# Masks of the first three score pairs of chunks 1 to 3 put on by VectorE through PSUM banks 6 and 7, with two places for their int8 masks

## The chip, the cores and the metric

One core of one Trainium2 chip. The metric is device microseconds of one execution, the median of the runs shown.

## The reference, cut to what matters

Two graph layers on 4096 nodes with 128 channels, each added to its input and followed by a layer norm. The first is a spectral filter with the matrix `adj`; the second is attention over all nodes, masked by `adj`:

```python
x = _layernorm(x + _L0_gnn_ref(x, evals, adj, t))   # adj.T @ x, scaled, adj @ that
Wh = x @ W
e = leaky_relu((Wh @ a[:d])[:, None] + (Wh @ a[d:])[None, :], 0.2)
e = where((adj > 0) | eye(N), e, -9e15)
x = _layernorm(x + softmax(e, axis=1) @ Wh)
```

## The kernel before, in words

The kernel streams `adj` twice for the filter (until about 519 us of the span) and meanwhile writes int8 masks of it to memory (`mask_dram`, one block of 256 KB for each pair of key tiles and chunk of queries). The attention follows. Its work is cut into four chunks of 1024 queries (`c` = 0 to 3) and 32 tiles of 128 keys (`t`), two tiles to a pair (`j` = 0 to 15). A score tile is 128 keys by 1024 queries in fp32, in SBUF (`score_tile(t)`, in `work` or `late_rows`; all 32 stand at once and are used again by the next chunk). One tile goes through these steps:

- **lift**: the leaky score minus a shift. VectorE's form (L1128, one instruction at L1140) does it at once from `slope_src`, a column of `slope_dst` and the shift, which lies in PSUM banks 4 and 5. GpSimd's form (L520, L524) needs ScalarE to `bend` the tile first (L931, L938) and the shift copied to SBUF (`keep_shift`, L1173). `POOL_TILES` says which tiles are GpSimd's: 3, 16, 16 and 12 of the 32 in chunks 0 to 3.
- **mask**: `add_mask(c, j)` (L527, L531): GpSimd issues an accumulating DMA that reads the int8 block and adds it to the pair's two fp32 tiles, 1 MB in SBUF.
- **exponent**: ScalarE (L925, L928), tile by tile in order, behind the pair's mask add.
- **attend**: TensorE (L744, L758), tile by tile in order, accumulates `values` times the tile in PSUM, bank 0 and 1 (2 and 3 for some). Four matmul records belong to a tile. A tile's place is free for the next chunk when it is through.

Beside this VectorE makes the shift of the next chunk: it takes the least over all keys of mask plus score, an int8 block at a time (`take_nearest`, L1179; two instructions for a pair, `take_both`). 4 pairs are taken in chunk 0, 12 in chunk 1 and 12 in chunk 2, at the tile steps of `LATE_STEPS`; each take reads the one before. TensorE then transposes the result (`turn_nearest`, L688, L699, at tile 16), VectorE finds the least (`find_least`, L1144), TensorE spreads it (`spread_least`, L703, L708, at tile 19), VectorE makes the shift (`make_shift`, L1166) and keeps it, and the next chunk's lifts may begin. TensorE waits at tile 16 of chunks 1 and 2 for the takes, and for the rows of the groups of the chunk before (`finish_attention`, L1238: L1242, L1248, statistics), since all of them share PSUM banks 6 and 7 (`ROWS_BANK`, `PROJ_BANK`).

The first 24 tiles of chunk 0 use an early shift, so their sum is scaled (`scale_first_sum`, L1301, which also counts `factor_used`) and added to the rest (`join_sums`, L1255, L1261, when chunk 0 is through). TensorE's first product of chunk 1 waits for `factor_used`, since it writes the banks that `scale_first_sum` reads.

SP's queue issues the int8 blocks of the takes (`load_pens`, L393, L403) into eight places, in the order of the takes; a place is loaded again when its take is done. The first load for chunk 1's takes waits for `factor_used`, since its place lies over `first_sum`. Places 5 and 6, over the first 4 KB of a partition of `nearest`, are not used. The order on each engine is written out by hand:

```python
for c in range(1, CHUNKS):                       # VectorE, L1307
    for t in range(TILES):
        if t not in POOL_TILES[c]: lift(c, t)
        if c == 1 and t == 2: scale_first_sum()
        if c == 1 and t == 6: join_sums()
        ...
        if t in LATE_STEPS.get(c, ()): take_both(n); n += 1
```

Of the kernel before, what the change touches and what calls it, by code (L numbers as in the profile page):

```python
# [35 lines left out]
def build(nc, x, adj, evals, t, W, a, out):  # L36
# [12 lines left out]
    TILES = N // P  # L49
# [23 lines left out]
    JOINED = CHUNKS - 1  # L73
    POOL_TILES = {
        0: (27, 29, 31),
        1: tuple(t for t in range(TILES) if t % 2 == 1),
        2: tuple(t for t in range(TILES) if t % 2 == 1),
        3: tuple(t for t in range(TILES) if t % 5 in (2, 4)),
    }

# [70 lines left out]
    def lifts_by(engine, c, t):  # L151

        there = sum(len(POOL_TILES[b]) for b in range(c)) + sum(e <= t for e in POOL_TILES[c])
        return there if engine == "pool" else c * TILES + t + 1 - there
# [5 lines left out]
    def lows(g, k):  # L160

        return sum(not whole(h, i) for h in range(g + 1) for i in range(TILES if h < g else k + 1))

# [4 lines left out]
    with ExitStack() as ctx:  # L168
# [178 lines left out]
        mask_added = [sem(f"mask_added{j}") for j in range(PAIRS)]  # L347
        probs_ready = sem("probs_ready")
# [7 lines left out]
        def _(sp):  # L356
# [47 lines left out]

            def load_x(g):
                sp.dma_start(x_rows[:, :, :], rows_of_group(x, g)).then_inc(xg_in, 16)
# [42 lines left out]
            for i in range(2):  # L449
                sp.wait_ge(x1_out[i], 16 * GROUPS // 2)  # L450
            load_x1(0)
            for c in range(1, CHUNKS):
                for t in range(TILES):
                    if t in LATE_STEPS.get(c, ()):
                        n = load_many_pens(1)
                    if (c, t) == (1, 12):
                        load_x1(1)
                    if (c, t) == (1, 26):
                        write_rows(0)
                        load_x1(2)  # L460
                    if (c, t) == (2, 2):
                        write_rows(1)
                        load_x1(3)
                    if (c, t) == (2, 26):
                        write_rows(2)
                        load_x1(4)
                    if (c, t) == (3, 2):
                        write_rows(3)
                        load_x1(5)
# [8 lines left out]
        def _(pool):  # L478
# [48 lines left out]
            def add_mask(c, j):  # L527
                pool.wait_ge(lifted_vector, lifts_by("vector", c, 2 * j + 1))
# [6 lines left out]
            for g in range(GROUPS):  # L535
                for k in range(1, TILES, 2):
# [5 lines left out]
                    if g == GROUPS - 1 and k in EARLY_ADDS:  # L542
                        masks_written(1)
                        add_mask(0, EARLY_ADDS.index(k))
            for c in range(CHUNKS):
                masks_written(2 * c + 1)
                for j in range(len(EARLY_ADDS) if c == 0 else 0, PAIRS):
                    for t in range(0 if j == 0 else 2 * j + 2, min(2 * j + 4, TILES)):
                        if t in POOL_TILES[c]:
                            lift(c, t)  # L550
                    add_mask(c, j)
# [8 lines left out]
        def _(pe):  # L560
# [202 lines left out]
            def turn_attended(i):  # L763
                pe.wait_ge(shift_made, 2 + i // 2 + (1 if i // 2 < 3 else 0))
                if i % 2 == 1:
                    pe.wait_ge(rows_taken, i)
# [43 lines left out]
        def _(act):  # L810
# [114 lines left out]
            def exponent(c, t):  # L925

                act.wait_ge(mask_added[t // 2], 16 * (c + 1))
# [91 lines left out]
        def _(dve):  # L1019
# [108 lines left out]
            def lift(c, t):  # L1128
# [5 lines left out]
                else:  # L1134
# [4 lines left out]
                dve.wait_ge(shift_made, 1 if early else c + 2)  # L1139
                nc.vector.scalar_tensor_tensor(  # L1140
                    halves(score_tile(t)), halves(slope_src[:, c * CHUNK:(c + 1) * CHUNK]), slope_dst[:, t:t + 1],
# [141 lines left out]
            lifts(22, 23)  # L1283
            dve.wait_ge(sumT_ready, GROUPS)
# [3 lines left out]
            lifts(24, 25)  # L1288
            take_both(n + 2)
# [3 lines left out]
            lifts(26, 28)  # L1293
# [5 lines left out]
            keep_shift(1)  # L1299

# [6 lines left out]
            for c in range(1, CHUNKS):  # L1307
                finish = iter(())
                for t in range(TILES):
                    if t not in POOL_TILES[c]:  # L1310
                        lift(c, t)
                    if c == 1 and t == 2:
# [55 lines left out]
```

## Time and profile before

| | |
|---|---|
| median of 3 runs | 799.46 us (799.23 to 799.52) |
| profiled execution | 800.43 us |
| its span | 797.7 us |
| TensorE, VectorE, ScalarE, GpSimd busy in the span | 95%, 80%, 75%, 53% |
| DMA, attention stage (519 to 797 us), mean | 267 GB/s, 81.3% of 16 engines by the accumulating adds |

The span runs from the first to the last instruction; the rest of the execution's time lies around it. Durations below are of this one execution. A busy share is a mean over stages with different limits, so the stage has to be read by itself: the attention begins near 519 us, chunk 1's products at 583.83, chunk 2's at 665.51, chunk 3's at 730.23. In a timeline row the bracket tells how long the engine stood idle before the row and who released it; "xN" are merged instructions of one line.

### The profile page before, as it was taken

What the parts mean: (1) busy time and instruction counts of PE and PEld (TensorE: products, weight loads), DVE (VectorE), ACT (ScalarE), POOL (GpSimd) and SP (SyncE); (2) the same over time, 40 slices, a digit from 0 to 9 for tenths busy, and PEclk for the clock granted to TensorE, in tenths of its full rate; (3) what the DMA queues carried; (4) which work ended last, traced back from release to release, by engine and by line L of the source; (5) the groups of instructions that cost most, each with busy time, mean ns of one, the idle gap of its engine ahead of it and who ended that gap; (6) DMA issues with size and microseconds to landing.
All of it is one profiled execution on the core that took longest, in us unless ns stands there. A gap on an engine that the chain in (4) does not pass through costs nothing. (4 is left out here: it accounts for less than half of the span.)

```text
span 797.7 us, 10824 instructions
## 1 busy us (share of the span) xinstructions
PE 756.7 (95%) x3358; PEld 518.9 (65%) x3358; DVE 639.7 (80%) x879; ACT 601.1 (75%) x886; POOL 419.0 (53%) x296
## 2 busy tenths in 40 slices
PE   7999999999999999999999999999998598899995
PEld 5788888888888888888877656544443253354442
DVE  5999999998775776789889779899669988979703
ACT  6788888886878787777777756859976777888582
POOL 1000000003676676777877757831955879679901
PEclk9999999999999999999999999999999889989998
DMA  8999999996889898998979995997999999999993
GB/s 339 417 416 415 416 417 416 417 412 248 277 270 323 286 309 285 318 304 276 355 271 326 322 319 175 295 256 206 267 301 280 277 303 295 292 293 287 286 286 88
DMA packets 100517, 246.05 MB, mean 308 GB/s; under 512 B 5843, under 2 KB 59253, under 8 KB 84213
## 3 DMA queue, kind: packets, MB, share of 16 engines
q1 hardware_dynamic: 90912, 178.28, 61.6%
q0 software_dynamic: 9216, 67.11, 30.8%
q8 instruction: 22, 0.36, 0.2%
q14 instruction: 27, 0.21, 0.1%
q10 hardware_dynamic: 340, 0.08, 0.1%
HBM read 174.15 MB, written 20.97 MB: 245 GB/s over the span
## 5 line engine op out<-in xcount | busy, mean ns | idle before, releaser
L501 POOL TENSOR_SCALAR mask<-adjT_high 128x512 int8<-128x512 f32 x96 | 157.4, 1642 | 248.1 <-ACT adjT_high L956 247.9
L1035 DVE TENSOR_TENSOR adjT_low<-ps,adjT_high 128x512 fp32r<-128x512 f32 x192 | 128.7, 686 | 52.6 <-ACT adjT_high L956 51.7
L1035 DVE TENSOR_TENSOR split_low<-work,split_high 128x1024 fp32r<-128x1024 f32 (+1 forms) x129 | 155.8, 1216 | 16.0 <-ACT split_high L837 4.6
L727 PEld LDWEIGHTS ps<-ident,work 128*128 128x128 f32 x1024 | 126.6, 140 | 52.3 <-issue 30.1
L837 ACT ACTIVATE split_high<-work 128x1024 fp32r<-128x1024 f32 x127 | 133.7, 1061 | 32.6 <-PE ps L578 23.1
L727 PE MATMUL ps<-ident,work 128*128 128x128 f32 x1024 | 152.9, 272 | 0.0
L956 ACT ACTIVATE adjT_high<-ps 128x512 fp32r<-128x512 f32 x192 | 113.1, 597 | 49.1 <-PE ps L727 44.1
L758 PE MATMUL ps<-work,values 128*128 128x512 f32 x256 | 115.1, 601 | 5.5 <-ACT work L928 5.5
L758 PE MATMUL ps<-late_rows,values 128*128 128x512 f32 x256 | 116.4, 611 | 2.7 <-ACT late_rows L928 2.7
L578 PE MATMUL ps<-split_high,adjT_high 128*128 128x512 f32 x256 | 100.2, 391 | 4.9 <-DVE split_low L1035 4.9
L578 PE MATMUL ps<-split_high,adjT_low 128*128 128x512 f32 x256 | 99.7, 389 | 0.0
L578 PE MATMUL ps<-split_low,adjT_high 128*128 128x512 f32 x256 | 99.6, 389 | 0.0
L623 PE MATMUL ps<-adjT_high,split_high 128*128 128x512 f32 x192 | 91.5, 477 | 2.1 <-DVE adjT_low L1035 1.8
L758 PEld LDWEIGHTS ps<-late_rows,values 128*128 128x128 f32 x256 | 49.6, 197 | 64.3 <-issue 58.2
L758 PEld LDWEIGHTS ps<-work,values 128*128 128x128 f32 x256 | 47.9, 192 | 64.3 <-issue 52.5
L928 ACT ACTIVATE work<-work,bias_dst 128x1024 f32<-128x1024 f32 x64 | 70.4, 1142 | 21.8 <-DMA work<-mask_dram 21.8
L928 ACT ACTIVATE late_rows<-late_rows,bias_dst 128x1024 f32<-128x1024 f32 x64 | 70.2, 1137 | 14.0 <-DMA late_rows<-mask_dram 14.0
L524 POOL TENSOR_TENSOR late_rows<-base_rows,late_rows 128x1024 f32<-128x1024 f32 x25 | 71.3, 2934 | 12.3 <-DVE base_rows L1175 12.3
L623 PE MATMUL ps<-adjT_low,split_high 128*128 128x512 f32 x192 | 75.7, 394 | 0.0
L623 PE MATMUL ps<-adjT_high,split_low 128*128 128x512 f32 x192 | 74.9, 390 | 0.0
L501 POOL TENSOR_SCALAR mask<-adjT_whole 128x512 int8<-128x512 f32 x32 | 58.1, 1818 | 24.9 <-ACT adjT_whole L956 24.8
L524 POOL TENSOR_TENSOR work<-base_rows,work 128x1024 f32<-128x1024 f32 x22 | 64.3, 3105 | 9.0 <-DVE base_rows L1175 9.0
(116 smaller groups left out, 1195.3 us busy)
## 6 DMA issues: line engine op xcount, KB each, us to landing
work<-in_adj SPq DMA_DIRECT2D x32, 2048.0 KB, 9.7
work<-in_adj SPq DMA_DIRECT2D x63, 1024.0 KB, 12.9
work<-mask_dram POOLq DMA_DIRECT2D x32, 1024.0 KB, 10.0
late_rows<-mask_dram POOLq DMA_DIRECT2D x32, 1024.0 KB, 10.0
mask_dram<-mask SPq DMA_DIRECT2D x64, 256.0 KB, 3.5
turned_pens<-mask_dram SPq DMA_DIRECT2D x34, 256.0 KB, 4.4
pens<-mask_dram SPq DMA_DIRECT2D x30, 256.0 KB, 5.2
x_rows<-in_x SPq DMA_DIRECT2D x32, 64.0 KB, 10.0
```

The costliest lines, as they stand in the source:

```text
L501: nc.gpsimd.tensor_scalar(mask[:, batch % MASKS, first:first + GW], turned_part(g, k), 0.0, None, ALU.is_le).then_inc(masks_pool, 1)
L524: nc.gpsimd.tensor_tensor(halves(score_tile(t)), base_rows[:, c % 2, :, :], halves(score_tile(t)), ALU.subtract).then_inc(lifted_pool, 1)
L578: mm = nc.tensor.matmul(ps[:, 2 * q + b, :], xs[:, s, :], adjs[:, cols], start=(first and s == 0 and n == 0), stop=(last and s == SLOTS - ...
L623: mm = nc.tensor.matmul(ps[:, 4 + g % 2, :], ys[:, m, :], adjs, start=(m == 0 and n == 0), stop=(m == TILES - 1 and n == 2))
L727: mm = nc.tensor.transpose(ps[:, k % 4, u * P:(u + 1) * P], work[:, s, c:c + P], ident[:, :])
L758: mm = nc.tensor.matmul(ps[:, bank + b, :], values[:, t, :], score_tile(t)[:, b * GW:(b + 1) * GW], start=(t in starts), stop=(t in stops))
L837: nc.scalar.activation(piece_parts(q)[0], work[:, s, q * PIECE:(q + 1) * PIECE], ACT.Copy)\
L928: nc.scalar.activation(score_tile(t), score_tile(t), ACT.Exp, bias=bias_dst[:, t:t + 1], scale=-SCALE)\
L956: nc.scalar.activation(part[:, k % 4, :], ps[:, k % 4, :], ACT.Copy)\
L1035: return nc.vector.tensor_tensor(low, whole, high.bitcast(fp32), ALU.subtract)
```

## The change

Pairs 0, 1 and 2 of chunks 1, 2 and 3 (six tiles each, "hand" tiles) get their mask from VectorE instead of from an accumulating DMA. VectorE lifts such a tile into PSUM banks 6 and 7 and then adds the int8 block, which SP loads into place 5 or 6, writing the masked tile to its place in SBUF. With one pair of banks, each lift waits for the add before it. All six hand tiles are VectorE's; GpSimd's 16 tiles of chunks 1 and 2 now are the odd ones from 7 on and 14, 20, 26, and in chunk 3 it has 10. In chunk 1 VectorE lifts five own tiles first (6, 8, 10, 12, 16), in chunks 2 and 3 two (6, 8), then the hand tiles, then the rest. `scale_first_sum` moves from tile step 2 to step 5, behind the hand tiles. In chunk 0's tail a take pair moves ahead of `make_shift`, and tile 26 is lifted ahead of the next take pair. GpSimd issues chunk 0's adds, and the first one of chunk 1, ahead of the lifts of the next pair. SP loads the first two hand blocks ahead of the loop, the others at the steps of `HAND_STEPS`, each when the block before in its place is used.

```diff
+    HAND_PAIRS = {0: (), 1: tuple(range(3)), 2: tuple(range(3)), 3: tuple(range(3))}
+    HAND_TILES = 2 * 3
     POOL_TILES = {
         0: (27, 29, 31),
-        1: tuple(t for t in range(TILES) if t % 2 == 1),
-        2: tuple(t for t in range(TILES) if t % 2 == 1),
-        3: tuple(t for t in range(TILES) if t % 5 in (2, 4)),
+        1: tuple(t for t in range(HAND_TILES, TILES) if t % 2 == 1 or t in (14, 20, 26)),
+        2: tuple(t for t in range(HAND_TILES, TILES) if t % 2 == 1 or t in (14, 20, 26)),
+        3: tuple(t for t in range(HAND_TILES, TILES) if t % 5 in (2, 4)),
     }
+    VECTOR_AHEAD = {0: 0, 1: 5, 2: 2, 3: 2}
+    VECTOR_ORDER = {}
+    for c in range(CHUNKS):
+        hand = [2 * j + i for j in HAND_PAIRS[c] for i in range(2)]
+        own_tiles = [t for t in range(TILES) if t not in POOL_TILES[c] and t not in hand]
+        ahead = VECTOR_AHEAD[c]
+        VECTOR_ORDER[c] = own_tiles[:ahead] + hand + own_tiles[ahead:]
...
+    HANDS = [(c, j) for c in range(CHUNKS) for j in HAND_PAIRS[c]]
+    HAND_PLACES = (5, 6)
+    HAND_STEPS = {(c - 1, 14 + j) if j < 2 else (c, 3): h for h, (c, j) in enumerate(HANDS) if h > 1}
...
+            def load_hand(h):
+                c, j = HANDS[h]
+                if h < len(HAND_PLACES):
+                    sp.wait_ge(nearest_turned, 2)
+                else:
+                    sp.wait_ge(hand_masked, 2 * (h - len(HAND_PLACES) + 1))
+                sp.dma_start(pen_places[HAND_PLACES[h % 2]], mask_dram[j, c, :, :, :]).then_inc(hand_in[h % 2], 16)
...
             for i in range(2):
                 sp.wait_ge(x1_out[i], 16 * GROUPS // 2)
+            for h in range(2):
+                load_hand(h)
             load_x1(0)
             for c in range(1, CHUNKS):
                 for t in range(TILES):
+                    if (c, t) in HAND_STEPS:
+                        load_hand(HAND_STEPS[c, t])
                     if t in LATE_STEPS.get(c, ()):
...
             def add_mask(c, j):
-                pool.wait_ge(lifted_vector, lifts_by("vector", c, 2 * j + 1))
+                for t in (2 * j, 2 * j + 1):
+                    if t not in POOL_TILES[c]:
+                        pool.wait_ge(lifted_vector, lifts_by("vector", c, t))
...
+            first_add = (1, HAND_TILES // 2)
             for c in range(CHUNKS):
                 masks_written(2 * c + 1)
                 for j in range(len(EARLY_ADDS) if c == 0 else 0, PAIRS):
+                    if c == 0 or (c, j) == first_add:
+                        add_mask(c, j)
                     for t in range(0 if j == 0 else 2 * j + 2, min(2 * j + 4, TILES)):
                         if t in POOL_TILES[c]:
                             lift(c, t)
-                    add_mask(c, j)
+                    if c > 0 and j not in HAND_PAIRS[c] and (c, j) != first_add:
+                        add_mask(c, j)
...
             def turn_attended(i):
                 pe.wait_ge(shift_made, 2 + i // 2 + (1 if i // 2 < 3 else 0))
+                pe.wait_ge(hand_masked, HAND_TILES * min(i // 2 + 1, JOINED))
...
             def exponent(c, t):
-                act.wait_ge(mask_added[t // 2], 16 * (c + 1))
+                if t // 2 in HAND_PAIRS[c]:
+                    act.wait_ge(hand_masked, 2 * HANDS.index((c, t // 2)) + t % 2 + 1)
+                else:
+                    act.wait_ge(mask_added[t // 2], 16 * sum(t // 2 not in HAND_PAIRS[b] for b in range(c + 1)))
...
             def lift(c, t):
...
+                by_hand = t // 2 in HAND_PAIRS[c]
+                if by_hand and (c, t) != (1, 0):
+                    dve.wait_ge(hand_masked, 2 * HANDS.index((c, t // 2)) + t % 2)
                 nc.vector.scalar_tensor_tensor(
-                    halves(score_tile(t)), halves(slope_src[:, c * CHUNK:(c + 1) * CHUNK]), slope_dst[:, t:t + 1],
+                    ps[:, 6:8, :] if by_hand else halves(score_tile(t)),
+                    halves(slope_src[:, c * CHUNK:(c + 1) * CHUNK]), slope_dst[:, t:t + 1],
                     first_shift if early else shift, ALU.min, ALU.add).then_inc(lifted_vector, 1)
...
             lifts(22, 23)
+            take_both(n + 2)
             dve.wait_ge(sumT_ready, GROUPS)
             for b in range(MASKS):
                 dve.wait_ge(mask_out[b], GROUPS * SLOTS // MASKS * 32)
             make_shift(0, 1)
-            lifts(24, 25)
-            take_both(n + 2)
+            lifts(24, 25, 26)
             take_both(n + 3)
             n += len(FIRST_TASKS)
             keep_shift(0)
-            lifts(26, 28)
+            lifts(28)
...
+            def add_pen(c, t):
+                h = HANDS.index((c, t // 2))
+                dve.wait_ge(hand_in[h % 2], 16 * (h // 2 + 1))
+                dve.wait_ge(lifted_vector, lifts_by("vector", c, t))
+                nc.vector.scalar_tensor_tensor(halves(score_tile(t)),
+                                               halves(pen_places[HAND_PLACES[h % 2]][:, t % 2, :]),
+                                               1.0, ps[:, 6:8, :], ALU.mult, ALU.add).then_inc(hand_masked, 1)
...
             for c in range(1, CHUNKS):
                 finish = iter(())
+                lifted = 0
                 for t in range(TILES):
-                    if t not in POOL_TILES[c]:
-                        lift(c, t)
-                    if c == 1 and t == 2:
+                    upto = VECTOR_ORDER[c].index(t) + 1 if t in VECTOR_ORDER[c] else lifted
+                    for tile in VECTOR_ORDER[c][lifted:upto]:
+                        lift(c, tile)
+                        if tile < HAND_TILES:
+                            add_pen(c, tile)
+                    lifted = max(lifted, upto)
+                    if c == 1 and t == HAND_TILES - 1:
                         scale_first_sum()
```

## Rows read from the trace of the kernel before

**Rows 1.** Windows in chunks 1 and 2: busy PE, PEld, DVE, ACT, POOL; clock, DMA share, GB/s

```profile
584.00:649.00 65.00, 51.87 (x128) 24.16 (x128) 59.60 (x79) 45.37 (x55) 39.67 (x27) 0.89 1.00 286
...
663.00:716.00 53.00, 47.75 (x128) 23.01 (x128) 44.37 (x66) 45.77 (x56) 39.15 (x26) 0.94 1.05 293
```

**Rows 2.** TensorE's timeline: start, length, line, operation, records, idle time before

```profile
555.00 1.06 PE L699 MATMUL ps<-ident,nearest 128*128 128x128 f32 x8 [0.80 <-DVE nearest L1192]
...
561.51 22.48 PE L758 MATMUL ps<-late_rows,values 128*128 128x512 f32 x52
...
625.80 1.56 PE L699 MATMUL ps<-ident,nearest 128*128 128x128 f32 x8 [3.17 <-DVE turned L1248]
...
638.16 3.78 PE L708 MATMUL ps<-ident,least 128*128 128x128 f32 x16 [4.43 <-DVE least L1146]
...
698.88 1.94 PE L699 MATMUL ps<-ident,nearest 128*128 128x128 f32 x8 [3.04 <-DVE nearest L1196]
...
781.53 4.74 PE L758 MATMUL ps<-late_rows,values 128*128 128x512 f32 x10 [0.48 <-ACT late_rows L928]
...
788.35 0.63 PE L630 MATMUL ps<-ident,turned 128*128 128x128 f32 x4 [0.78 <-ACT turned L974]
```

**Rows 3.** Waits, 566 to 649 us: us in total, times, longest

```profile
PE ps L758 <- ACT work L928: 3.3, 4, 2.1
...
PE ps L758 <- ACT late_rows L928: 2.2, 1, 2.2
```

**Rows 4.** VectorE's timeline, end of chunk 0 and chunk 1

```profile
565.72 2.46 DVE L1140 SCALAR_TENSOR_TENSOR work<-slope_src,slope_dst,ps 128x1024 f32<-128x1024 f32 x2
570.30 1.23 DVE L1305 TENSOR_TENSOR turned<-ps,turned 128x1024 f32<-128x1024 f32 x1 [2.11 <-PE ps L758]
...
584.03 0.69 DVE L1261 TENSOR_TENSOR sumT<-ps,turned 128x512 f32<-128x512 f32 x1 [10.13 <-PE ps L758]
...
585.59 1.29 DVE L1194 TENSOR_SCALAR ps<-turned_pens,minus_dst 128x1024 f32<-128x1024 int8 x1
...
637.42 0.68 DVE L1146 TENSOR_REDUCE least<-ps 128x4 f32<-128x512 f32 x1
```

**Rows 5.** VectorE's timeline, chunk 2

```profile
645.91 1.27 DVE L1140 SCALAR_TENSOR_TENSOR work<-slope_src,slope_dst,ps 128x1024 f32<-128x1024 f32 x1
...
676.55 0.18 DVE L1242 RECIPROCAL one_over_sum<-ps 128x4 f32<-128x4 f32 x1 [2.75 <-PE ps L630]
...
697.45 1.28 DVE L1196 SCALAR_TENSOR_TENSOR nearest<-pens,minus_dst,ps 128x1024 f32<-128x1024 int8 x1
```

**Rows 6.** VectorE's timeline: four takes in a row, ten lifts in a row

```profile
549.32 5.53 DVE L1192 SCALAR_TENSOR_TENSOR nearest<-pens,minus_dst,nearest 128x1024 f32<-128x1024 int8 x4
...
713.75 12.00 DVE L1140 SCALAR_TENSOR_TENSOR work<-slope_src,slope_dst,ps 128x1024 f32<-128x1024 f32 x10
```

**Rows 7.** Groups by line, 530 to 797 us: count, busy us, mean ns

```profile
L1199 DVE SCALAR_TENSOR_TENSOR ps<-pens,minus_dst,ps 128x1024 f32<-128x1024 int8 x23 | 29.5, 1284 | 1.6
...
L1196 DVE SCALAR_TENSOR_TENSOR nearest<-pens,minus_dst,ps 128x1024 f32<-128x1024 int8 x1 | 1.3, 1280 | 0.1
```

**Rows 8.** SP's timeline: the first two loads for the late takes

```profile
571.61 0.84 SPq L403 DMA_DIRECT2D turned_pens<-mask_dram  x2
```

**Rows 9.** DMA issues at 572, 597 and 613 us: size, us from issue to landing

```profile
pens<-mask_dram SPq DMA_DIRECT2D x2, 256.0 KB, 18.2
turned_pens<-mask_dram SPq DMA_DIRECT2D x1, 256.0 KB, 12.4
...
pens<-mask_dram SPq DMA_DIRECT2D x1, 256.0 KB, 6.0
...
pens<-mask_dram SPq DMA_DIRECT2D x1, 256.0 KB, 2.6
```

**Rows 10.** ScalarE's timeline in chunk 3: exponents of two pairs behind their mask adds

```profile
754.18 2.19 ACT L928 ACTIVATE late_rows<-late_rows,bias_dst 128x1024 f32<-128x1024 f32 x2 [1.45 <-DMA late_rows<-mask_dram]
757.82 2.19 ACT L928 ACTIVATE late_rows<-late_rows,bias_dst 128x1024 f32<-128x1024 f32 x2 [1.45 <-DMA late_rows<-mask_dram]
```

More of the change, by code:

```diff
@@ L151, in lifts_by @@
     def lifts_by(engine, c, t):
-        there = sum(len(POOL_TILES[b]) for b in range(c)) + sum(e <= t for e in POOL_TILES[c])
-        return there if engine == "pool" else c * TILES + t + 1 - there
+        if engine == "pool":
+            return sum(len(POOL_TILES[b]) for b in range(c)) + sum(e <= t for e in POOL_TILES[c])
+        return sum(len(VECTOR_ORDER[b]) for b in range(c)) + VECTOR_ORDER[c].index(t) + 1
     def whole(g, k):
@@ L347, in build @@
         mask_added = [sem(f"mask_added{j}") for j in range(PAIRS)]
+        hand_in = [sem(f"hand_in{i}") for i in range(len(HAND_PLACES))]
+        hand_masked = sem("hand_masked")
         probs_ready = sem("probs_ready")
```

## The prediction

> **What bounds the kernel now.** I read the end first: the chain of waits, then the windows of the attention stage, then each engine's timeline. The profiled execution took 800.43 us, its span 797.7 us with 2.7 us around it; it lies 1.0 us above the median of 799.46 us, so I work with differences and add them to the median. In the windows [rows 1] the DMA engines are full in every chunk, which is what the change relieves; the reader is to see that VectorE is full there too (59.60 of 65 us in chunk 1). Which of them the end hangs on is in TensorE's timeline [rows 2]. From 698.88 us TensorE runs to 788.35 us with two gaps, 0.48 and 0.78 us. So the end is fixed by the moment at which `turn_nearest` of chunk 3 starts, and its releaser is VectorE's last take (L1196). One chunk earlier the two largest gaps have the same releaser: 3.17 us until VectorE's L1248, 4.43 us until its `find_least`. TensorE's waits for ScalarE in chunk 1, which itself waited for mask adds, are five of 3.3 + 2.2 = 5.5 us together [rows 3], ahead of these waits for VectorE, in which they vanish.
>
> So VectorE's list is what counts. It begins chunk 1 at 565.72 us, sits idle 10.13 us before `join_sums` at 584.03 (for chunk 0's last product), starts the takes at 585.59 and ends the last `find_least` at 638.1 [rows 4]. In chunk 2 it runs from 645.91 to the closing take at 697.45 plus 1.28, with one idle time of 2.75 us [rows 5].
>
> **Prices.** Ten lifts in a row take 12.00 us, so independent instructions start 1.19 us apart; four takes, each waiting for the one before, take 5.53 us, so dependent ones start 1.42 us apart [rows 6]. A lift that writes PSUM and the mask add that reads it occur nowhere now. Nearest are the take with PSUM out (1284 ns) and the closing take, int8 and PSUM in, SBUF out (1280 ns) [rows 7], beside 1.27 us of the lift [rows 5]; I take them as equal. Each hand tile is lift, then add, and the next lift waits for that add (one pair of banks): 1.42 + 1.42. Bounds: 1.19 each if the waits cost nothing, 1.42 plus 0.2 if PSUM writes are slower.
>
> The rows give 0.23 us for a wait on the engine's own instruction. The Trainium skill, VectorE: DVE Perf Modes, section The DRAIN you can't avoid, says that a semaphore between two VectorE operations adds nothing; by that the hand tiles would take 1.19 an instruction. This case's rows don't agree (1.42 against 1.19), so I keep the dearer price; the other is a rival.
>
> **Tail of chunk 0.** A take pair moves ahead of `make_shift`, where VectorE waits for TensorE, so the next `turn_nearest`, for which TensorE had stood idle 0.80 us [rows 2], starts earlier by up to that; VectorE's first lift of chunk 1 comes at about 564.9 instead of 565.72. GpSimd issues chunk 0's last adds ahead of its lifts; SP issues two hand loads of some 0.4 us each (two such take 0.84 us [rows 8]). Both lie where nobody waits: GpSimd has 16 lifts in chunks 1 and 2 as before and three adds fewer, ScalarE no more bends.
>
> **Chunk 1.** VectorE lifts five tiles (5.95 us), then twelve hand instructions (11 x 1.42 + 1.19 = 16.8 us), then `scale_first_sum` (1.21): 564.9 + 5.95 + 16.8 + 1.21 = 588.9 us. The third hand load waits for the first pair's masks at about 576.4 (564.9 + 5.95 + 3 x 1.42 + 1.28) and is wanted nine dependent starts into the hand tiles, at 583.6; 6 us of landing fits. Nothing behind it on SP is held, since that waits for `factor_used` anyway. That is the step that costs: `scale_first_sum` was done at 571.5 [rows 4], now 588.9. Two queues stand behind it. TensorE's first product of chunk 1 waits (5.8 us from 583.2, chunk 0's end); this is covered, because TensorE (22.48 us for 13 tiles, 1.73 a tile [rows 2]; 0.9 for two transposed sums) would be through tile 16 near 589 + 17 x 1.73 + 0.9 = 619, somewhat later by the lowered clock that follows a wait (eight transposes took 1.94 us behind 3.04 us of it, 1.06 behind 0.80 [rows 2]), and waits there for VectorE until about 629. If that cover went, it would cost up to 5.8 us. SP's first pen load for the late takes waits for the same count: issued at 571.61 before [rows 8], now at 589.2. Landings in this stage are 2.6 to 18.2 us [rows 9]; with few mask adds open then I take 6.0, the row of 597 us. The first take then starts at 595.2 instead of 585.59.
>
> From there VectorE has less to do: seven lifts stand earlier. Three of them (8, 10, 12) parted two takes and save 0.96 each, four save 1.19: 7.6 us of 638.1 - 585.59 = 52.5. So `find_least` ends at 595.2 + 44.9 = 640.1, **2.0 us later** than before, and with it `spread_least`, the shift, and chunk 2. Landings of 2.6 and 12.4 give -1.4 and +8.4.
>
> **Chunk 2.** Ahead of the closing take VectorE had 12 lifts; now 7 own lifts, 6 hand lifts and 6 adds, so 7 more: 8.3 us. The added dependences (six adds, two lifts straight behind an add, two takes side by side) are 9 x 0.23 = 2.1. The 2.75 us idle at the reciprocal goes away, since VectorE now comes there after TensorE. 8.3 + 2.1 - 2.75 = **7.6 us later**. The sixth hand load stands on SP ahead of the 15th take's load and waits for the first pair of chunk 2, 10.3 us after the first lift (lifts 6, 8, 0, an add, a take pair of 2.61, lift, add); what is behind lands in about 6 to 10 us and is wanted, counted the same way, 21.1 us after that lift: nothing, or up to 3 us with landings as long as 12.4 [rows 9]. Pair 5's add now waits for a lift 33 us into the chunk and comes some 3 us late for tile 10, covered by TensorE's wait behind tile 16 (3.04 + 7.6 us).
>
> **Chunk 3.** VectorE has 22 lifts and 6 adds instead of 20 lifts; its list ends 2 x 1.19 + 16.8 + 14 x 1.19 = 35.9 us after the shift, at 713.75 now [rows 6], instead of 24. TensorE starts 16.5 us after the shift (at 730.23 now) and wants tile 31 at about 70; the rows of group 4, which it waits for behind tile 12 (16.5 + 13 x 1.73 + 0.4 = 39.4), are done at 37.2: nothing. Fewer mask adds don't shorten it: TensorE has no gap to give back, though adds there come 3.64 us apart [rows 10].
>
> **Sum.** 2.0 + 7.6 = 9.6 us: 810.0 against this execution's 800.43, **809.0** against the median. Removed are nine mask adds of 3.64 us of DMA, 33 us, with nine issues: hidden, because VectorE's list ends last in chunks 1 and 2 and TensorE in chunk 3.
>
> **Rivals.** (A) Faster: the full DMA queue is the bound and VectorE keeps up. Then 5.5 + 0.48 + 0.80 = 6.8 us of gaps go: 792.7. For it: DMA share 1.00 to 1.05 and ScalarE's waits for adds [rows 1, 10]. Against: the releasers of 625.80, 638.16 and 698.88 [rows 2]. It decides from the point where the closing take of chunk 2 ends before 698.7. (B) The waits inside hand tiles cost nothing, 1.19 throughout: `scale_first_sum` ends 2.5 us earlier and chunk 2 loses 2.1 less, so 809.0 - 4.6 = 804.4. For it, only that the operands differ from the takes'; against it [rows 6]. (C) The pens come late: four loads issued into a full queue landed after up to 12.4 and 18.2 us [rows 9]. With 12.4 for the first, 6.4 more, and 1.5 for the hand load of chunk 2: 817. Against: few adds are open at 589. (D) No difference: TensorE turns out late by as much for another reason, 799.5; nothing in the rows speaks for it.
>
> **How the numbers follow.** Forecast 0.63, A 0.12, B 0.06, C 0.13, D 0.06. The forecast's own spread from the bounds of the landing is 809.0 - 3.4 to 809.0 + 6.4, 805.6 to 815.4. B (804.4, less 1.4 with early pens) and C widen it to 803 to 817.5, which leaves out A and D, 0.18. A change under 0.2% (1.6 us, about what a measurement of this kernel can tell from none) is D: faster 0.12, same 0.06, slower 0.82.
>
> **What would show it.** In the changed profile: the first L758 of chunk 1 released by `scale_first_sum` near 589; the first take near 595, released by the pen load; `find_least` near 640; dependent hand instructions 1.42 apart; the closing take of chunk 2 some 60 us after that chunk's first lift; TensorE waiting over 10 us behind tile 16 of chunk 2 and without a gap afterwards; fewer ScalarE waits for DMA. Wrong would be a closing take before 699, a gap that moved into chunk 3, or pens that were there when VectorE came.

## The result, and the profile after

The changed kernel takes 812.5 us (median of four, 811.65 to 814.55) beside 799.49 us before: ratio 1.0154, interval 1.0137 to 1.0171, so 13 us slower where 9.6 were forecast. The profiled execution took 812.52 us with a span of 810.1 us, 12.4 more than before. Line numbers have moved: the products of the attention are L793, `turn_nearest` L734, `spread_least` L743, a lift L1182, the mask add of a hand tile (`add_pen`) L1348, takes L1235 to L1242, `find_least` L1189.

TensorE's timeline after, with the columns of [rows 2]:

```profile
554.54 1.06 PE L734 MATMUL ps<-ident,nearest 128*128 128x128 f32 x8 [0.36 <-DVE nearest L1235]
...
588.41 11.89 PE L793 MATMUL ps<-work,values 128*128 128x512 f32 x22 [5.27 <-ACT work L967]
...
629.28 1.63 PE L734 MATMUL ps<-ident,nearest 128*128 128x128 f32 x8 [0.34 <-DVE turned L1291]
...
641.48 3.78 PE L743 MATMUL ps<-ident,least 128*128 128x128 f32 x16 [5.43 <-DVE least L1189]
...
711.35 1.94 PE L734 MATMUL ps<-ident,nearest 128*128 128x128 f32 x8 [5.84 <-DVE nearest L1239]
...
793.18 4.74 PE L793 MATMUL ps<-late_rows,values 128*128 128x512 f32 x10 [0.41 <-ACT late_rows L967]
...
800.00 0.63 PE L665 MATMUL ps<-ident,turned 128*128 128x128 f32 x4 [0.78 <-ACT turned L1013]
```

Against [rows 2], `turn_nearest` at the end of chunk 0 comes 0.5 us earlier, `spread_least` in chunk 1 3.3 us later (641.48 against 638.16), `turn_nearest` in chunk 2 12.5 us later (711.35 against 698.88), and the last row 11.65 later. So all of the loss is there by 711 us. The 0.8 us given back are there before chunk 3: the twelve products behind these transposes take 6.64 us (7.39 before), at a mean granted clock of 0.79 of full speed (0.71 before); the transposes ran at 0.50, the lower level of 1.2 GHz, in both. Chunk 3 adds nothing. The first gap in chunk 1, 5.27 us at 588.41, is put down to ScalarE; the wait that ended there is for `scale_first_sum`, which VectorE finished at 588.27 (next fence), and in experiment e1, which brings that forward, the gap is gone.

VectorE's timeline after, with the columns of [rows 4]:

```profile
564.78 4.85 DVE L1182 SCALAR_TENSOR_TENSOR work<-slope_src,slope_dst,ps 128x1024 f32<-128x1024 f32 x4
...
573.49 1.29 DVE L1182 SCALAR_TENSOR_TENSOR ps<-slope_src,slope_dst,ps 128x1024 f32<-128x1024 f32 x1
574.89 1.22 DVE L1348 SCALAR_TENSOR_TENSOR work<-nearest_pens,ps 128x1024 f32<-128x1024 int8 x1
576.24 1.29 DVE L1182 SCALAR_TENSOR_TENSOR ps<-slope_src,slope_dst,ps 128x1024 f32<-128x1024 f32 x1
...
587.05 1.22 DVE L1356 TENSOR_TENSOR turned<-ps,turned 128x1024 f32<-128x1024 f32 x1
...
595.36 1.29 DVE L1237 TENSOR_SCALAR ps<-turned_pens,minus_dst 128x1024 f32<-128x1024 int8 x1 [5.48 <-DMA turned_pens<-mask_dram]
...
635.17 1.15 DVE L1142 TENSOR_SCALAR minus_mean<-mean_var 128x4 f32<-128x4 f32 x1
...
640.74 0.68 DVE L1189 TENSOR_REDUCE least<-ps 128x4 f32<-128x512 f32 x1
...
649.23 2.46 DVE L1182 SCALAR_TENSOR_TENSOR work<-slope_src,slope_dst,ps 128x1024 f32<-128x1024 f32 x2
...
698.06 1.68 DVE L1142 TENSOR_SCALAR minus_mean<-mean_var 128x4 f32<-128x4 f32 x1
...
704.32 1.29 DVE L1242 SCALAR_TENSOR_TENSOR ps<-pens,minus_dst,ps 128x1024 f32<-128x1024 int8 x1 [0.49 <-DVE ps L1242]
...
709.93 1.28 DVE L1239 SCALAR_TENSOR_TENSOR nearest<-pens,minus_dst,ps 128x1024 f32<-128x1024 int8 x1
```

Read it in order. Lift and add of a hand tile start 1.40 us apart, add and next lift 1.35. `scale_first_sum` (L1356) ends at 588.27; the first take waits 5.48 us for int8 masks (issued at 588.35, landed after 7.0 us) and starts at 595.36; the second reduction ends at 641.42. Chunk 2, from its first lift to the end of the closing take, is 709.93 + 1.28 - 649.23 = 62.0 us long; before it was 697.45 + 1.28 - 645.91 = 52.8 [rows 5]. So chunk 2 loses 9.2 us and chunk 1 3.3. The two rows of L1142 show what was not foreseen: an instruction on 4 columns that takes 1.15 and 1.68 us (at 622.52 the same took 0.16).

The windows after, with the columns of [rows 1]:

```profile
584.00:649.00 65.00, 49.06 (x119) 23.66 (x120) 53.52 (x73) 37.93 (x48) 34.85 (x23) 0.84 0.81 231
663.00:716.00 53.00, 40.07 (x98) 17.83 (x97) 50.48 (x67) 33.06 (x38) 32.97 (x21) 0.94 0.75 218
```

The DMA was relieved, as the change intends: its share falls from 1.00 and 1.05 to 0.81 and 0.75. VectorE, in the second window, rises from 44.37 to 50.48 of 53 us.

### The profile page after: what moved, and what is told of

Read it like the earlier page. It is cut to its first block and busy times, and to the rows that moved or that the text cites. A ratio compares the mean times of both kernels' runs of the same rounds, so it can differ in the third digit from the quotient of the medians.

```text
span 810.1 us, 10862 instructions
## 1 busy us (share of the span) xinstructions
PE 757.8 (94%) x3358; PEld 519.1 (64%) x3358; DVE 666.4 (82%) x899; ACT 598.0 (74%) x884; POOL 404.9 (50%) x285
## 5 line engine op out<-in xcount | busy, mean ns | idle before, releaser
L793 PE MATMUL ps<-work,values 128*128 128x512 f32 x256 | 115.5, 604 | 12.3 <-ACT work L967 12.2
L793 PE MATMUL ps<-late_rows,values 128*128 128x512 f32 x256 | 116.7, 612 | 5.6 <-ACT late_rows L967 5.6
L793 PEld LDWEIGHTS ps<-work,values 128*128 128x128 f32 x256 | 48.2, 193 | 71.4 <-issue 53.3
L793 PEld LDWEIGHTS ps<-late_rows,values 128*128 128x128 f32 x256 | 49.4, 197 | 67.0 <-issue 56.7
L553 POOL TENSOR_TENSOR late_rows<-base_rows,late_rows 128x1024 f32<-128x1024 f32 x29 | 84.9, 3155 | 3.7 <-DVE base_rows L1218 3.7
L967 ACT ACTIVATE work<-work,bias_dst 128x1024 f32<-128x1024 f32 x64 | 69.6, 1139 | 19.4 <-DMA work<-mask_dram 18.5
L967 ACT ACTIVATE late_rows<-late_rows,bias_dst 128x1024 f32<-128x1024 f32 x64 | 71.0, 1137 | 12.3 <-DMA late_rows<-mask_dram 12.3
L562 POOL DMA_DIRECT2D late_rows<-mask_dram x32 | 41.3, 1352 | 49.7 <-DVE late_rows L1182 48.2
```

The costliest lines, as they stand in the source:

```text
L553: nc.gpsimd.tensor_tensor(halves(score_tile(t)), base_rows[:, c % 2, :, :], halves(score_tile(t)), ALU.subtract).then_inc(lifted_pool, 1)
L562: pool.dma_start(score_pair(j), mask_dram[j, c, :, :, :].rearrange("p i n -> p (i n)"), accum_op=ALU.add).then_inc(mask_added[j], 16)
L793: mm = nc.tensor.matmul(ps[:, bank + b, :], values[:, t, :], score_tile(t)[:, b * GW:(b + 1) * GW], start=(t in starts), stop=(t in stops))
L967: nc.scalar.activation(score_tile(t), score_tile(t), ACT.Exp, bias=bias_dst[:, t:t + 1], scale=-SCALE)\
```

## The experiments

Each time stands beside the kernel before on the same chip: 800.23 us for e1 to e4, 799.91 for e5 to e8, 800.22 for e9 to e11. Where two kernels of different sets are compared, it is by their differences to it; the change stands 13.0 us above.

The executions that the traces show do not reach the attention at the same moment: one and the same product of TensorE starts at 552.32 us before the change and 552.31 after it, but at 551.39 in e1, 551.64 in e7, 552.74 in e11 and 553.54 in e10. Where moments of two executions are compared, this offset is taken off.

**Undoing parts of the change (e1, e2, e3).** e1 puts the scaling ahead of the hand tiles:

```diff
                     for tile in VECTOR_ORDER[c][lifted:upto]:
+                        if (c, tile) == (1, 0):
+                            scale_first_sum()
                         lift(c, tile)
...
-                    if c == 1 and t == HAND_TILES - 1:
-                        scale_first_sum()
```

> Changed kernel, with scale_first_sum ahead of chunk 1's hand tiles (behind the five own lifts) and nothing else moved. Theory V (VectorE's in-order list sets chunks 1 and 2): the scaling ends near 572 instead of 588.3, the late takes' first blocks are there when VectorE comes, the first take starts near 590 instead of 595.4, the last find_least of chunk 1 ends near 636 instead of 641.4, and the whole is 5.4 us shorter, 807. Rival D (the full DMA queue sets the pace): no step of the mask adds is moved, so 812.5. Rival P (TensorE's late start of chunk 1 is what cost, not the takes): about 807 too, but with TensorE arriving at the transposes of tile 16 without waiting for VectorE.

806.33 us, ratio 1.0086 (1.0069 to 1.0102). TensorE's timeline of e1:

```profile
634.94 3.78 PE L743 MATMUL ps<-ident,least 128*128 128x128 f32 x16 [5.55 <-DVE least L1189]
...
704.78 1.94 PE L734 MATMUL ps<-ident,nearest 128*128 128x128 f32 x8 [5.69 <-DVE nearest L1239]
```

Both rows stand 6.5 us ahead of those after the change, as does the first take (588.81 against 595.36); 0.9 of it is the offset, so 5.6 are the edit's, where 5.4 were expected. In time e1 is 6.1 us above before, so 6.9 of the 13.0 are back. One moved step, 1.22 us long, costs that, because the load for the takes waits for its count. The edit also ends TensorE's wait of 5.27 us, but that wait was not the cost: from the first take to the end of the second reduction VectorE's list is 46.1 us long in both, without a wait for TensorE, and TensorE still waits 5.55 us for it at `spread_least`. With the scaling moved back, chunk 1 is a gain: `spread_least` comes 2.3 us earlier than before the change, 0.9 of it from the tail of chunk 0.

e2 leaves the hand tiles out of chunk 2 alone, and e3 does both:

```diff
-    HAND_PAIRS = {0: (), 1: tuple(range(3)), 2: tuple(range(3)), 3: tuple(range(3))}
+    HAND_PAIRS = {0: (), 1: tuple(range(3)), 2: (), 3: tuple(range(3))}
...
-        2: tuple(t for t in range(HAND_TILES, TILES) if t % 2 == 1 or t in (14, 20, 26)),
+        2: tuple(t for t in range(TILES) if t % 2 == 1),
...
```

> Changed kernel without hand tiles in chunk 2: its 16 pairs get their masks by accumulating DMA and GpSimd lifts the odd tiles, as before the change. Theory V: VectorE's list from chunk 2's first lift to the closing take is 52.8 us again instead of 62.0, and the whole is about 9 us shorter, 803.5. Rival D: three more mask adds of 3.6 us in a full queue, so not shorter than 812.5 and up to 11 us longer.

805.63 us, ratio 1.0067 (1.0046 to 1.0087): 5.4 us above before, 1.4 more than expected. Its chunk 2 (first lift 650.17, closing take 704.25 + 1.28) is 55.4 us long, not 52.8, with 3.83 us idle at the reciprocal (2.75 before [rows 5]) and 1.0 us of waits for masks.

> Both of the edits: scale_first_sum ahead of the hand tiles of chunk 1, and no hand tiles in chunk 2. Theory V: the two terms add, 812.5 - 5.4 - 9.2 = 798, level with or a little under the kernel before the change (799.5). Rival D: 812 or more, since the adds of chunk 2 come back.

800.61 us, ratio 1.0004 (0.9991 to 1.0017). Alone the two edits give back 6.9 and 13.0 - 5.4 = 7.6, together 12.6: all of the loss but 0.4 us, though 1.9 less than the sum. The 798 expected was missed for the reason seen in e2: chunk 2 is 55.3 us long, with waits of 1.41 and 0.33 us for masks.

**The short instruction that takes over 1 us (e5).** GpSimd's timeline after:

```profile
631.32 4.97 POOL L553 TENSOR_TENSOR late_rows<-base_rows,late_rows 128x1024 f32<-128x1024 f32 x2
...
694.20 5.49 POOL L553 TENSOR_TENSOR late_rows<-base_rows,late_rows 128x1024 f32<-128x1024 f32 x2
```

These lifts end at 636.29 and 699.69; the two long instructions of VectorE end at 636.32 and 699.74. It looks as if they wait until GpSimd's lift is over. e5 makes the same two statistics by another instruction, which leaves out the 1e-5 added to the variance:

```diff
-                nc.vector.tensor_scalar(minus_mean[:, turn % 2, :], mean_var[:, :, 0], -1.0, None, ALU.mult)
-                nc.vector.tensor_scalar(var[:, turn % 2, :], mean_var[:, :, 1], EPS, None, ALU.add)\
+                nc.vector.tensor_reduce(minus_mean[:, turn % 2, :], mean_var[:, :, 0:1], X, ALU.add, negate=True)
+                nc.vector.tensor_reduce(var[:, turn % 2, :], mean_var[:, :, 1:2], X, ALU.add)\
```

> Changed kernel, with the two 4-column statistics steps of VectorE (minus_mean and var, lines 1142 and 1143) made by a reduction over one column instead of a tensor_scalar; this leaves out the 1e-5 that is added to the variance. Theory G (the tensor_scalar form waits for GpSimd, with which it shares something, whenever GpSimd is in the middle of a lift): the 1.15, 1.68, 1.17 and 7.28 us of line 1142 become 0.2 us, VectorE's list is 1.0 us shorter in chunk 1 and 1.5 us in chunk 2, and the whole 2.5 us shorter, 810.0. Rival S (these are waits for a count of another engine, as the order of the statement's waits suggests): the same lengths again, 812.5.

810.7 us, ratio 1.0133 (1.0112 to 1.0153); its interval overlaps that of the change, so the time alone doesn't decide. The trace does. VectorE's timeline of e5:

```profile
635.18 0.15 DVE L1142 TENSOR_REDUCE minus_mean<-mean_var 128x4 f32<-128x4 f32 x1
...
697.01 0.15 DVE L1142 TENSOR_REDUCE minus_mean<-mean_var 128x4 f32<-128x4 f32 x1
...
707.36 1.28 DVE L1239 SCALAR_TENSOR_TENSOR nearest<-pens,minus_dst,ps 128x1024 f32<-128x1024 int8 x1
```

At 635.18 it stands within 0.01 us of the change (635.17). Then each instruction takes 0.15, and the closing take comes 2.57 us earlier (1.03 of it in chunk 1), and the span is 2.3 shorter. So of the 2.9 us by which the closing take came later than forecast (12.5 against 9.6), 2.6 were this wait.

**Is VectorE's list all that counts? (e4, e6, e9, e10, e11)** If it were, filling its 10.13 us of idle time [rows 4] would make the kernel before faster. e4 lifts VectorE's tiles 6 to 22 of chunk 1 there, with nothing of the change:

```diff
                 for t in range(TILES):
-                    if t not in POOL_TILES[c]:
-                        lift(c, t)
+                    early = range(6, 23) if (c, t) == (1, 6) else ()
+                    for tile in early or (() if c == 1 and 6 <= t < 23 else (t,)):
+                        if tile not in POOL_TILES[c]:
+                            lift(c, tile)
```

> Kernel before the change, with one edit: VectorE lifts its tiles 6 to 22 of chunk 1 ahead of join_sums, in the 10 us in which it stood idle; no hand tiles, all mask adds by DMA. Theory V: eight lifts leave the list between the first take and find_least, which ends some 7 us earlier; TensorE's waits at tiles 16 and 19 of chunk 1 shrink by that until TensorE itself binds, so 793 (6.5 us faster than 799.5). Rival D: the same number of mask adds through the same queue, so chunk 1 is no shorter and the time stays at 799.5.

A miss: 809.84 us, ratio 1.0123 (1.0106 to 1.0140), 10 us slower where a gain was expected. VectorE's timeline of e4:

```profile
585.64 1.29 DVE L1194 TENSOR_SCALAR ps<-turned_pens,minus_dst 128x1024 f32<-128x1024 int8 x1
...
616.99 2.71 DVE L1199 SCALAR_TENSOR_TENSOR ps<-turned_pens,minus_dst,ps 128x1024 f32<-128x1024 int8 x2 [16.33 <-DMA turned_pens<-mask_dram]
619.61 0.18 DVE L1242 RECIPROCAL one_over_sum<-ps 128x4 f32<-128x4 f32 x1
```

The takes start on time, now side by side, and the sixth pair waits 16.33 us for its masks. Behind it stand the reciprocal and the rows that it divides, and for these TensorE stands still 11.23 us, to 621.05. SP had issued that load at 591.27, when the second pair's place was free; it landed 25.7 us later. In the kernel before the same load, issued at 592.17, took 7.7. The DMA queues of e4 from 598 to 617 us (packets, MB, time of the packets as a share of the engines):

```profile
q0 software_dynamic: 663, 4.89, 93.3%
q1 hardware_dynamic: 669, 0.58, 11.6%
```

and of the kernel before in the same stretch:

```profile
q0 software_dynamic: 539, 4.01, 77.8%
q1 hardware_dynamic: 783, 1.37, 19.1%
```

The bytes together are nearly the same (5.5 and 5.4 MB). With the tiles lifted early, GpSimd issued its adds 2.9 to 3.2 us apart (585.42 to 597.92), faster than the 3.64 us at which adds land one after the other [rows 10]; before, each waited for a lift between takes, and they went out 3.8 to 7.0 us apart (589.78 to 618.38). So the adds (software queue) had taken the place of the int8 loads (hardware queue). e6 first tried to hold the adds back:

```diff
+                if c == 1 and j > 4:
+                    pool.wait_ge(probs_used, TILES + 2 * j - 7)
                 pool.dma_start(score_pair(j), mask_dram[j, c, :, :, :].rearrange("p i n -> p (i n)"),
```

> Kernel before the change with VectorE's tiles 6 to 22 of chunk 1 lifted ahead of join_sums, as in the run that came out at 809.8, and one wait more: GpSimd issues the mask add of pair j of chunk 1 (from pair 5 on) only when TensorE has used 2j - 7 tiles of that chunk. Theory Q (the early lifts let GpSimd put eleven 1 MB adds into the queue at once, and the takes' blocks landed behind them, 16 us late): paced, the blocks land in 4 to 8 us, no take waits over 2 us, find_least ends near 632 and the whole is 794. Rival R (the lifts ahead themselves cost, for instance through ScalarE's order): 805 to 810 again.

Another miss: 811.96 us, ratio 1.0147 (1.0129 to 1.0165). The adds went out later (the last at 606.50), but the software queue still took 94.8% of the DMA from 598 to 617 us, and the same load, issued at 591.65, again landed after 25.7 us and made VectorE wait 16.32. Held back by TensorE's progress the adds were issued 3.6 to 4.4 us apart, hardly slower than they land; that the queue could not empty for this reason fits, and wasn't tried further. Two things were still mixed: the late masks, and the reciprocal behind them. e9 takes the second away by dividing ahead of the fourth pair; e10 and e11 take the bytes away (three quarters of eleven masks are left out), with e4's order and with the order of before:

```diff
+                    if (c, t) == (1, 10):
+                        for _ in finish_attention(0):
+                            pass
-                    if t == 14 and c < JOINED:
+                    if t == 14 and c == 2:
```

```diff
+                cut = 512 if c == 1 and j > 4 else 2 * CHUNK
-                pool.dma_start(score_pair(j), mask_dram[j, c, :, :, :].rearrange("p i n -> p (i n)"),
+                pool.dma_start(score_pair(j)[:, 0:cut],
+                               mask_dram[j, c, :, :, :].rearrange("p i n -> p (i n)")[:, 0:cut],
```

> The kernel before with VectorE's tiles 6 to 22 of chunk 1 lifted ahead (as in e4_before_ahead, 809.8 us), and the division of chunk 0's first attended half (reciprocal, four row updates, statistics) brought ahead of the fourth pair of nearest masks. In e4 the sixth pair waited 16.33 us for its int8 masks, the reciprocal stood behind it (619.61), and TensorE stood 11.23 us at the turn of the second sums that needs it. Theory B (bytes): the int8 loads share the DMA with mask adds that GpSimd queues as soon as tiles are lifted; the wait of some 16 us stays, VectorE's list is shorter behind it by the 2.9 us that were moved, and the whole time is 805 to 808 us; the gap of TensorE before the second turn is gone all the same. Theory O (order): it was the division behind the late masks that cost the time; with TensorE free, most of the 10 us comes back: 798 to 802 us.

808.91 us, ratio 1.0114 (1.0091 to 1.0137). TensorE's timeline of e9:

```profile
608.85 0.60 PE L630 MATMUL ps<-ident,turned 128*128 128x128 f32 x4
...
636.06 1.97 PE L699 MATMUL ps<-ident,nearest 128*128 128x128 f32 x8 [18.75 <-DVE turned L1248]
```

TensorE's gap at the second turn is gone and comes back whole at the next thing it needs of VectorE, which still waited 13.55 + 1.65 + 1.70 us for masks. The time is slightly above the 805 to 808 us of theory B and far from the 798 to 802 of theory O: order isn't the cause.

> The tiles lifted ahead as in e4_before_ahead, and GpSimd's mask adds of pairs 5 to 15 of chunk 1 bring only the first 512 of 2048 columns (leaves out three quarters of these masks; the eleven adds fall from 1 MB to a quarter each). Theory B (bytes): with the DMA free the int8 masks land in 2 to 4 us, the wait of 16.33 us is under 3 us, VectorE, which began 8 lifts (9.5 us) ahead, closes chunk 1's list 7 to 9 us earlier than before (second reduction at 628 to 631 instead of 637.42), and the whole time is 788 to 794 us. Theory O (order, not bytes): the wait stays over 10 us, 805 to 810 us.

795.21 us, ratio 0.9931 (0.9911 to 0.9950).

> The kernel before, unchanged in order, with the same eleven adds of chunk 1 cut to 512 of 2048 columns (leaves out three quarters of these masks). It asks what bounds chunk 1 before the change. Theory V (VectorE's list alone): nothing hangs on the adds, the second reduction stays at 636.5 to 638 and the whole time within 2 us of before, 798 to 800 us. Rival A (the DMA is the bound as well): masks land earlier, the list closes 3 us or more earlier, 790 to 796 us.

800.11 us, ratio 0.9992 (0.9977 to 1.0007). VectorE's timeline of e10:

```profile
605.26 2.71 DVE L1201 SCALAR_TENSOR_TENSOR ps<-turned_pens,minus_dst,ps 128x1024 f32<-128x1024 int8 x2 [3.69 <-DMA turned_pens<-mask_dram]
...
634.17 0.68 DVE L1148 TENSOR_REDUCE least<-ps 128x4 f32<-128x512 f32 x1
```

and of e11:

```profile
637.84 0.68 DVE L1148 TENSOR_REDUCE least<-ps 128x4 f32<-128x512 f32 x1
```

The pair settles it for chunk 1. With the order of before, three quarters less of eleven adds move nothing (637.84 less the offset of 0.42 is 637.42, as in [rows 4]), though the DMA is at 0.49 and 0.36 of its time from 600 to 620 us. With the tiles lifted ahead the same saving takes the wait from 16.33 to 3.69 us and gives 14.6 us against e4. Its second reduction is 4.5 us earlier than before (offset 1.22 taken off), not the 7 to 9 expected, and its time a little above the 788 to 794: a wait of 3.69 was left, and takes that no lift parts start 1.42 apart. So chunk 1 of the kernel before is set by VectorE's list, with the full DMA close behind it: the DMA takes over as soon as VectorE's takes are closer together. For chunk 2 the same was not tried.

**A smaller version (e7, e8).** Both limits point to few hand tiles in VectorE's idle time, where they take adds off the DMA as well. e7 has e1's order, two hand pairs in chunk 1 and none later:

```diff
+    HAND_PAIRS = {0: (), 1: (0, 1), 2: (), 3: ()}
+    HAND_TILES = 2 * 2
...
+        1: tuple(t for t in range(HAND_TILES, TILES) if t % 2 == 1 or t in (20, 26)),
...
+    VECTOR_AHEAD = {0: 0, 1: 6, 2: 0, 3: 0}
...
```

> Hand tiles only where VectorE stands idle: two pairs of chunk 1 and none in chunks 2 and 3, six own lifts and scale_first_sum ahead of them. Theory V: the first take starts near 586 instead of 590.9 (three pairs), find_least ends near 633, chunk 2 and 3 as before, so about 796, 0.4 to 0.5% under the kernel before. If the queue is the matter instead, three adds more than with hand tiles in all chunks: 800 or more, with takes waiting for their blocks in chunk 1.

796.88 us, ratio 0.9962 (0.9948 to 0.9977): faster than both kernels. VectorE's timeline of e7:

```profile
582.06 1.22 DVE L1348 SCALAR_TENSOR_TENSOR work<-nearest_pens,ps 128x1024 f32<-128x1024 int8 x1
583.20 0.68 DVE L1304 TENSOR_TENSOR sumT<-ps,turned 128x512 f32<-128x512 f32 x1
...
599.55 2.71 DVE L1242 SCALAR_TENSOR_TENSOR ps<-turned_pens,minus_dst,ps 128x1024 f32<-128x1024 int8 x2 [0.72 <-DMA turned_pens<-mask_dram]
...
631.55 0.68 DVE L1189 TENSOR_REDUCE least<-ps 128x4 f32<-128x512 f32 x1
```

The last hand tile ends as `join_sums` may begin: the idle 10.13 us are filled to the end. The takes stand side by side as in e4, and the sixth pair waits 0.72 us instead of 16.33. The second reduction is 5.2 us earlier than before (offset 0.68 taken off). Of that only 3.0 us arrive in the time, against the expectation that chunk 3 stays as it was. TensorE's and ScalarE's timelines of e7, chunk 3:

```profile
721.30 10.99 PE L793 MATMUL ps<-work,values 128*128 128x512 f32 x24
...
753.56 2.19 ACT L967 ACTIVATE late_rows<-late_rows,bias_dst 128x1024 f32<-128x1024 f32 x2 [1.42 <-DMA late_rows<-mask_dram]
757.23 2.19 ACT L967 ACTIVATE late_rows<-late_rows,bias_dst 128x1024 f32<-128x1024 f32 x2 [1.48 <-DMA late_rows<-mask_dram]
...
777.29 4.74 PE L793 MATMUL ps<-late_rows,values 128*128 128x512 f32 x10 [1.28 <-ACT late_rows L967]
```

From the first row's start to the last one's end chunk 3 takes 60.7 us, where it took 56.0 (730.23 to 781.53 + 4.74 [rows 2]), at a full granted clock in both. It begins earlier, and now the exponents come at the pace of the mask adds, 3.7 us apart, with the DMA at 1.02 to 1.05 of its time. So in chunk 3 of e7 the adds have become the limit; whether hand tiles there would pay on top of e7 was not tried.

e8 keeps the hand tiles of chunk 3 alone, where TensorE had next to no gap before; chunks 1 and 2 get back GpSimd's odd tiles, the order of lifts and the place of the scaling:

```diff
+    HAND_PAIRS = {0: (), 1: (), 2: (), 3: tuple(range(3))}
...
```

> Hand tiles in chunk 3 only (with the reordered tail of chunk 0). Theory V: TensorE has no gap in chunk 3, so three adds fewer give nothing there; the tail of chunk 0 gives 0.5 to 0.8 us: 798.7 to 799.5. Rival D (mask adds bind in chunk 3): up to 3 x 3.6 us less, 789 to 796.

798.37 us, ratio 0.9981 (0.9968 to 0.9994): a small gain, 1.5 us, where 0 to 0.8 were expected. The reordered tail of chunk 0 is in it too, so it can't be put down to the hand tiles. Eight instructions more on VectorE (two lifts, six adds) cost nothing there, and three adds less were not worth much.

## Why the prediction was right, and where it was off

- **VectorE's list sets the end: held.** The closing take of chunk 2 came 12.5 us later and the last row of TensorE 11.65. e11 excludes rival A for chunk 1 of the kernel before. A's limit is real all the same: e4, e6 and e9 ran into it when they lifted tiles in VectorE's idle 10 us, and so did chunk 3 of e7, which the prediction did not see.
- **Price of a dependent instruction: held.** 1.42 was taken, 1.35 to 1.40 measured. The Trainium skill (VectorE: DVE Perf Modes, The DRAIN you can't avoid) would have made it 1.19, rival B; the rows after don't agree with it for an instruction that waits for the one before it. An add and an instruction that doesn't wait for it start 1.14 apart (L1348 at 585.91, L1356 at 587.05), an add and the next lift 1.35.
- **Chunk 1: mechanism held, size off.** Forecast and measured: first lift 564.9 and 564.78, scaling done 588.9 and 588.27, first take 595.2 and 595.36 (masks landed after 7.0 us, so not rival C), second reduction done 640.1 and 641.42. That the first take agrees to 0.2 us is luck: the load went out 0.85 earlier than forecast and took 1.0 longer, and the 6.0 was one row chosen from landings of 2.6 to 18.2. The term "three of them parted two takes and save 0.96 each, four save 1.19" gave a list of 44.9 us; it was 46.1, and the wait of L1142 for GpSimd is 1.0 of that (e5).
- **Chunk 2: mechanism held, size off.** "8.3 + 2.1 - 2.75 = 7.6 us later" measured 9.2. Here L1142's wait was 1.5 (e5: 2.57 - 1.03), and one take waited 0.49; the rest of the list was as priced.
- **TensorE's late start in chunk 1 is covered: held, but not as described.** TensorE was to be through tile 16 near 619 and then wait for VectorE until about 629. It was through at 628.93 and waited 0.34:

```profile
622.78 1.28 ACT L905 ACTIVATE x_rows<-x_rows,minus_mean 128x128 f32<-128x128 f32 x4 [9.69 <-DVE var L1143]
...
625.15 3.78 PE L793 MATMUL ps<-late_rows,values 128*128 128x512 f32 x4 [5.23 <-ACT late_rows L967]
```

  ScalarE has a row step ahead of tile 16's exponent, and that step waited 9.69 us for VectorE's statistics. So TensorE waited here too for VectorE's list, by way of ScalarE. The prediction had read the same wait in the kernel before (the 2.2 us of [rows 3], at 620.64) as one for a mask add; there too ScalarE's row step waited for the statistics (1.55 us at 618.27).
- **What left chunk 2's wait behind tile 16 at 5.84 us, not "over 10":** TensorE had waited before it, 2.52 and 2.24 us at 689.63 and 695.58, for ScalarE behind a late add (7.82 us at 688.43). GpSimd had held that add back 21.47 us for VectorE's lift (at 682.12), where "some 3 us late" was forecast. That changed no end. The forecast that ScalarE waits less for DMA held for the sum (18.5 + 12.3 us after, 21.8 + 14.0 before), while the longest wait grew from 3.0 to 7.8.
- **Chunk 3 costs nothing: held** (0.41 and 0.78 us of gaps).
- **A slip in the range:** early pens were worth 3.4 us in the forecast's own sum (809.0 - 3.4), so with rival B they give 801.0, not 803. Nothing hung on it.

The step that failed is the sum's list of instructions: short ones were taken at the price that they had in the place before. VectorE's and GpSimd's timelines of the kernel before, chunk 2:

```profile
686.41 0.16 DVE L1103 TENSOR_SCALAR minus_mean<-mean_var 128x4 f32<-128x4 f32 x1
...
686.79 0.88 POOL L531 DMA_DIRECT2D late_rows<-mask_dram  x1 [1.58 <-DVE late_rows L1140]
```

There L1103 stands right behind a lift (L1140, 685.25) for which GpSimd stood idle 1.58 us before its next add. The change gives GpSimd both tiles of three pairs (14, 20, 26 beside the odd ones), so there it waits for no lift of VectorE, and its two lifts in a row (fence above) cover the place of the statistics. That the wait is for GpSimd's lift is shown by e5. That these tiles bring it there is read from the rows, and wasn't tried by itself; the other traces agree, as the instruction takes 1.15 us in chunk 1 of e2 and e7, where GpSimd has such pairs, and 0.17 in chunk 2 of both, where it has the odd tiles alone.

## What to carry to other kernels

When work moves to an engine with idle time, ask what stands behind it on that engine and who waits for that: here a 1.22 us step behind twelve instructions cost some 5.6 us, and moving it back and stopping where the idle time ended turned the loss into a gain of 0.4%. A resource that is full beside the bound can't be ruled out by undoing the bound alone; take away its bytes in both orders (e10, e11) and see which moves. A short instruction is priced at the place where it will stand, beside what the neighbour engine does there.

## What the runs showed of the hardware that was not expected

A `tensor_scalar` of VectorE on 4 columns, 0.16 us alone, lasted until GpSimd's running lift ended (1.15, 1.68); a `tensor_reduce` in its place took 0.15. The Trainium skill, SBUF — State Buffer, section Who interferes with whom, says that `tensor_scalar` can take a pair of ports that VectorE shares with GpSimd, one blocking the other for a whole instruction, and that `tensor_reduce` on trn2 never does; these runs agree in both. The wait can outlast one lift. VectorE's timeline of the kernel before, chunk 3:

```profile
743.86 10.16 DVE L1103 TENSOR_SCALAR minus_mean<-mean_var 128x4 f32<-128x4 f32 x1
```

Meanwhile four lifts of GpSimd ran one after the other, to 753.98.

A load of 256 KB took 25.7 us to land while 1 MB adds were queued (e4, e6, e9), though it is on another queue; in the kernel before it took 7.7. The two queues shared the engines, and the loads got 0.58 of 5.47 MB in 19 us of e4; no run here shows by which rule.
